# Cross-attention of a decoder layer: scores and maxima two heads at a time, one output bank, a shift of two operations, and input rows normalised on GpSimd

## The chip, the cores and the metric

One Trainium2 chip (trn2), one core of it. The metric is the device time of one launch in microseconds, of which the median of three runs is given. A profiled execution gives the span from the first to the last instruction, and a trace of every engine: PE (TensorE), PEld (its weight loads), DVE (VectorE), ACT (ScalarE), POOL (GpSimd), SP (SyncE).

## The reference

A decoder layer of three stages on x (16 batches, 256 rows, 128 columns), each added to its input: a grouped and partly compressed self-attention, a cross-attention, and a mixture of eight experts of which each row takes two. The change lies in the second stage and in the routing of the third, which runs inside the second:

```
n = (x - mean) / sqrt(var + 1e-5)                 # rows of 128
q = n @ Wq                                        # 16 heads of 8
k, v = split(concat(ctx, n) @ Wkv)                # 64 + 256 = 320 keys
dots = q k^T / sqrt(8); key j > query i + 64 masked
x = x + softmax(dots) @ v @ Wout + bout
gate = softmax(norm(x) @ Wg + bg); the two largest of eight, normalised
```

## The kernel before

The three stages follow each other; the cross-attention runs from about 557 to 1060 us of the span, the experts after it. A batch is two tiles of 128 rows. Rows are on partitions; x stays in SBUF (`x_all`).

A head is worked twice on PE. First as *scores* (`scores_products`, `scores_mask`): queries on partitions and keys in columns, 192 for the first half of the queries and 320 for the second, into a bank of PSUM; the causal mask is added by matmuls with an identity. From these DVE takes two maxima (`dve_max`, L778 and L779), one per half. Four heads are a unit. Per unit DVE clamps the negative maxima (L787), writes them as an fp16 high part (L789) and the rest as a low part (L790) into two extra rows of the queries; PE transposes these (`pe_shift`, L797), DVE copies them to SBUF (`dve_shifted`, L804). Then as *keys* (`keys_products`, `keys_mask`): keys on partitions and shifted queries in columns, so that the maximum is already subtracted; ACT takes the exponential (`act_exp`, L839); `pe_values` (L850) multiplies four heads with the values and with a column of ones. After two units `act_output` copies the sums, `pe_output` (L865) transposes them back into the same bank, and `dve_output` (L876, L878) divides. `tail` multiplies with Wout and adds to x (L902). The scores run six heads ahead (AHEAD = 6).

A head uses 32 of the 128 partitions of `QT` and `KT`, the group h % 4; keys of head h + 1 and scores of head h + 6 are in different groups and are issued in turns (`pe_both`).

The order of each engine is written out by hand in `pe_round`, `dve_round` and `act_round`: two batches (par 0 and 1), 16 heads each, and per head the pieces to be issued. `front` pieces are projections, high and low fp16 parts, and transposes of the next batch's keys (`KS` to `KT`) and queries (`QS` to `QT`, copied by DVE at head 7, L664); `early` pieces are the second next batch's statistics (head 11), normalised rows `h2` and x + bout (head 13, L634 and L640), fp16 parts (heads 14 and 15). `routed` rounds also carry the router of the two batches before: statistics and normalised rows (L147 to L160, DVE), transposes, logits, choice of two, ranks, and on GpSimd gates and scatter of the rows. GpSimd takes the root and reciprocal of the variances (L1110, L288).

The eight banks of PSUM: 0 and 1 scores of even and odd heads, 2 and 3 keys, 4 and 5 output sums of the two halves (`o_bank`), 6 and 7 (`X`, `Y`) projections, transposes and tail. The shift's transposes use bank 1, the router's transposes and logits bank 5, its ranks bank 6.

Of the kernel before, what the change touches and what calls it, by code (L numbers as in the profile page):

```python
# [87 lines left out]
class Router:  # L88
# [67 lines left out]
    def normalise(self, dve, n, half):  # L156
        if half == 0:
            dve.wait_ge(self.rstd_ready.sem, self.rstd_ready.value(n, 1))
        for i in (2 * half, 2 * half + 1):
            last = dve.tensor_scalar(self.rows[:, i, 0, 2:], self.x_tiles(n, i), self.mv[:, i, 0:1],  # L160
                                     self.rstd[:, i:i + 1], ALU.subtract, ALU.mult)
        if half == 1:
            last.then_inc(self.xn_ready.sem, 1)
# [345 lines left out]
class Cross:  # L509
# [12 lines left out]
    def __init__(self, k):  # L522
# [25 lines left out]
        self.s_ready = S("s_ready", H)  # L548
        self.max_done = S("max_done", H, 2)
# [14 lines left out]
        self.shift_step = S("shift_steps", 2)  # L564
        self.tail_step = S("tail_steps", 2, 1)
        self.steps = S("dve_steps", self.DVE_STEPS)
        self.X, self.Y = k.ps[:, 6, :], k.ps[:, 7, :]

    def alloc(self):

        k, sb, H = self.k, self.k.sb, self.HEADS
        self.mem = sb("x_mem", [self.MEM, P], F32)
# [11 lines left out]
        self.mcl = sb("x_mcl", [P, 2, 4, 2], F32)  # L584
# [10 lines left out]

    def o_bank(self, half):
        return self.k.ps[:, 4 + half, :]
# [18 lines left out]
    def dve_early(self, dve, st, b, j):  # L616
# [13 lines left out]
        if j == 13:  # L630
            dve.tensor_copy(self.mem[:, :], k.ctx_all[:, b, :])
            dve.wait_ge(self.rstd_ready.sem, self.rstd_ready.value(b, 1))
            for s in range(2):
                last = dve.tensor_scalar(self.h2[:, s, :], tile(s), self.mv[:, s, 0:1],  # L634
                                         self.rstd[:, s:s + 1], ALU.subtract, ALU.mult)
            last.then_inc(self.h2_ready.sem, 1)

            x = k.x_all[:, bass.ds(k.tile0 + b * 2, 2), :]
            dve.wait_ge(self.h2_ready.sem, self.h2_ready.value(b, 1))
            dve.tensor_tensor(x, x, bc(k.bout_sb[:, :], 1, 2), ALU.add).then_inc(self.bias_added.sem, 1)  # L640
# [5 lines left out]
    def dve_front(self, dve, b, par, j):  # L646
# [15 lines left out]
        if j == 7:  # L662
            dve.wait_ge(self.QT_ps.sem, self.QT_ps.value(b, 1))
            dve.tensor_copy(self.QT[:, par, :, :].rearrange("p g q -> p (g q)"), self.X.bitcast(F16))\  # L664
                .then_inc(self.QT_ready.sem, 1)

    def pe_early(self, pe, b, j, first=False):
        k = self.k
        if j == 14:
# [5 lines left out]
            last = pe.transpose(self.X[:, 0:self.MEM], self.mem[:, :], k.identF[0:self.MEM, 0:self.MEM])  # L675
# [48 lines left out]
    def act_front(self, act, b, par, j, first=False):  # L724
# [19 lines left out]
        if j in (5, 6):  # L744
            half = j - 5
            act.wait_ge(self.KT_ps.sem, self.KT_ps.value(b, half + 1))
            act.copy(self.KT[:, par, 2 * half:2 * half + 2, :].rearrange("p g q -> p (g q)"),
                     (self.Y, self.X)[half].bitcast(F16)[:, 0:6 * P]).then_inc(self.KT_ready.sem, 1)


    def scores_products(self, pe, b, par, h):
# [4 lines left out]
        pe.wait_ge(self.max_done.sem, self.max_done.value(b, h - 1))  # L756
# [3 lines left out]
    def scores_mask(self, pe, h):  # L760

        for at in (64, 384):
            last = pe.matmul(self.s_bank(h)[:, at:at + P], self.k.identB[:, :], self.k.maskq_x[:, :], start=False,  # L763
                             stop=True, skip_group_check=True)
        last.then_inc(self.s_ready.sem, 1)
# [5 lines left out]
    def pe_scores(self, pe, b, par, h):  # L771
        self.pe_multiply(pe, self.scores_products(pe, b, par, h))
        self.scores_mask(pe, h)

    def dve_max(self, dve, b, h):
        dve.wait_ge(self.s_ready.sem, self.s_ready.value(b, h + 1))
# [327 lines left out]
    def gpsimd(self, pool):  # L1104
# [14 lines left out]
        for i in range(1, k.B // 2):  # L1119
            if i * 2 + 2 < k.B:  # L1120
                rstd(i * 2 + 2)
# [1473 lines left out]
```

## Time and profile before

| | us |
|---|---|
| median of 3 runs (1243.86 to 1247.3) | 1246.19 |
| the profiled execution | 1246.47 |
| its span | 1244.6 |
| busy in the span: PE / DVE / ACT / POOL | 1036.7 / 890.7 / 566.0 / 309.4 |

A row of the timeline gives start, duration, engine, line, operation, the tile written and the tiles read, how many such instructions are merged, and in brackets how long the engine had been idle and what released it. L is a line of the kernel as printed above. Groups give total busy us and the mean ns of one instruction, then the idle time before them. PEclk is the granted clock of PE as a share of 2.4 GHz.

### The profile page before, as it was taken

To read this page: it belongs to the slowest core of one execution; us is meant where nothing else is said; L and a number is where in the kernel's file an instruction comes from. 1 tells how busy PE (TensorE), PEld (TensorE's weight loads), DVE (VectorE), ACT (ScalarE), POOL (GpSimd) and SP (SyncE) were. 2 spreads that over 40 slices of the span, in tenths; PEclk is the share of its full clock that TensorE was granted. 3 is DMA by queue.
4 is the path that set the end of the run, shared out by engine and by line. 5 is a ranking of instruction groups with operands and counts; after the bars stand their busy time and mean duration, and the time that the engine had idled before them with its cause. 6 is when DMAs were issued, how large, how long until landed. Compare 5 with 4: busy or idle time off the path is not lost.

```text
span 1244.6 us, 34085 instructions
## 1 busy us (share of the span) xinstructions
PE 1036.7 (83%) x13538; PEld 745.9 (60%) x13538; DVE 890.7 (72%) x3218; ACT 566.0 (45%) x1285; POOL 309.4 (25%) x406
## 2 busy tenths in 40 slices
PE   2589999999999999876888888888788887299991
PEld 1367777777777777653555555555455554199991
DVE  5579999999999998654777777777777764234444
ACT  1245555555555555322555444444445453065550
POOL 6322122222122222000000303131312113345552
PEclk9989999999999999986988888888888887599996
DMA  4000000000000019990000000000000000122225
GB/s 120 1 2 10 2 10 2 11 2 11 2 10 11 2 36 230 206 176 5 2 2 1 19 2 19 1 19 2 19 4 17 8 13 17 41 69 81 76 62 202
DMA packets 61242, 47.47 MB, mean 38 GB/s; under 512 B 6317, under 2 KB 55376, under 8 KB 60576
## 3 DMA queue, kind: packets, MB, share of 16 engines
q1 hardware_dynamic: 56496, 36.71, 13.5%
q0 software_dynamic: 4592, 8.60, 2.1%
q8 instruction: 110, 1.80, 0.6%
q14 instruction: 44, 0.36, 0.1%
HBM read 17.57 MB, written 28.64 MB: 37 GB/s over the span
## 4 chain that ended last, share of the span: by engine, by line
DVE 52%; PE 36%; issue 4%; POOL 2%; ACT 2%; SPq 2%; DMA 2%; POOLq 0%; DVEq 0%; ACTq 0%
PE ps L380 6%; DVE x_mneg L779 4%; PE ps L769 4%; PE ps L687 4%; PE ps L850 4%; DVE x_mneg L778 3%; DVE a_mneg L1619 3%; DVE a_mixm L1745 3%; DVE a_mneg L1622 2%; PE ps L819 2%; PE ps L763 1%; DVE a_mixm L1748 1%; PE ps L368 1%; PE ps L369 1%; PE ps L370 1%
## 5 line engine op out<-in xcount | busy, mean ns | idle before, releaser
L839 ACT ACTIVATE x_E<-ps 128x512 f32<-128x512 f32 x256 | 152.5, 608 | 73.8 <-PE ps L819 71.5
L778 DVE TENSOR_REDUCE x_mneg<-ps 128x1 f32<-128x192 f32 x256 | 90.0, 352 | 101.0 <-PE ps L763 99.9
L769 PE MATMUL ps<-x_QM,x_KT 32*128 32x256 f16 (+2 forms) x768 | 108.1, 251 | 23.5 <-DVE x_QM L804 12.3
L779 DVE TENSOR_REDUCE x_mneg<-ps 128x1 f32<-128x320 f32 x256 | 122.7, 479 | 0.0
L769 PE MATMUL ps<-x_KT,x_QT 24*128 24x192 f16 (+1 forms) x512 | 109.0, 296 | 0.8 <-issue 0.8
L1672 ACT ACTIVATE a_E<-ps 128x512 f32<-128x512 f32 x128 | 77.9, 609 | 57.6 <-PE ps L1664 57.6
L769 PEld LDWEIGHTS ps<-x_QM,x_KT 32*128 32x128 f16 x768 | 55.0, 96 | 64.6 <-DVE x_QM L804 21.0
L480 POOL DMA_INDIRECT expert_rows<-f_ost,f_idu x78 | 76.7, 983 | 66.3 <-DVE f_ost L449 53.0
L1702 ACT COPY a_OT<-ps 128x448 f32<-128x448 f32 x65 | 34.6, 532 | 124.2 <-PE ps L1683 124.2
L1579 POOL TENSOR_TENSOR a_rope<-a_qraw,rope_sb 128x144 f32<-128x144 f32 x32 | 15.9, 497 | 297.0 <-ACT a_sq L1535 297.0
L1664 PE MATMUL ps<-a_QT,a_KT 128*128 128x64 f16 (+2 forms) x1280 | 80.1, 211 | 0.0
L850 PE MATMUL ps<-x_E,x_V 128*10 128x256 f32 (+2 forms) x1560 | 79.2, 342 | 0.8 <-ACT x_E L839 0.8
L819 PE MATMUL ps<-maskk_x,identB 128*128 128x64 bf16 (+1 forms) x768 | 78.0, 214 | 0.0
L763 PE MATMUL ps<-maskq_x,identB 128*128 128x128 bf16 x512 | 76.3, 235 | 0.0
L380 PE MATMUL ps<-W2f,f_h 128*128 x624 | 75.9, 275 | 0.0
L1683 PE MATMUL ps<-a_E,a_V 128*64 128x64 f32 (+2 forms) x1300 | 74.2, 262 | 0.1
L380 PEld LDWEIGHTS ps<-W2f,f_h 128*128 128x128 f32 x624 | 72.7, 192 | 0.4
L1110 POOL TENSOR_TENSOR x_rstd<-x_ve,minus_half 128x2 f32<-128x2 f32 x16 | 11.3, 705 | 247.6 <-DVE x_ve L628 247.6
L446 DVE TENSOR_TENSOR f_o<-ps,b_all 128x256 f32<-128x256 f32 x39 | 16.5, 424 | 72.6 <-issue 64.2
L309 POOL DMA_INDIRECT sorted_rows<-r_rows,r_posu x64 | 62.7, 979 | 20.7 <-issue 20.7
L1664 PEld LDWEIGHTS ps<-a_QT,a_KT 128*128 128x128 f16 x1280 | 67.8, 99 | 0.1
L411 ACT ACTIVATE f_h<-ps,b_sb 128x256 f32<-128x256 f32 x156 | 61.4, 475 | 5.8 <-PE ps L370 1.7
(363 smaller groups left out, 2746.9 us busy)
## 6 DMA issues: line engine op xcount, KB each, us to landing
sorted_rows<-pad_row SPq DMA_DIRECT2D x8, 2080.0 KB, 27.8
f_xs<-sorted_rows SPq DMA_DIRECT2D x39, 130.0 KB, 2.2
f_y<-expert_rows SPq DMA_DIRECT2D x4, 1024.0 KB, 6.1
ffn_raw<-in_L_ffn_W_dram SPq DMA_DIRECT2D x8, 256.0 KB, 2.7
out_dram<-f_y SPq DMA_DIRECT2D x8, 256.0 KB, 5.3
expert_rows<-f_ost,f_idu POOLq DMA_INDIRECT x78
sorted_rows<-r_rows,r_posu POOLq DMA_INDIRECT x64, 2.3
ctx_all<-in_ctx_dram SPq DMA_DIRECT2D x1, 512.0 KB, 6.6
```

The costliest lines, as they stand in the source:

```text
L380: last = pe.matmul(k.ps[:, 6 + g, s * P:(s + 1) * P], self.h32[:, g, c, s * P:(s + 1) * P], w2, start=(c == 0 and s == 0), stop=(c == self ...
L480: pool.indirect_dma_start(k.y_dram[:, :], bass.IndirectOffsetOnAxis(ap=self.idu[:, t % (2 * self.OBUF), s:s + 1], axis=0), self.ost[:, b, ...
L763: last = pe.matmul(self.s_bank(h)[:, at:at + P], self.k.identB[:, :], self.k.maskq_x[:, :], start=False, stop=True, skip_group_check=True)
L769: pe.matmul(out, weights, moving, start=start, stop=False, skip_group_check=True)
L778: dve.tensor_reduce(m[:, 0:1], S[:, 0:192], AX.X, ALU.max, negate=True)
L779: dve.tensor_reduce(m[:, 1:2], S[:, 192:512], AX.X, ALU.max, negate=True)\
L819: last = pe.matmul(self.t_bank(h)[:, at:at + n], self.k.identB[:, :], self.k.maskk_x[:, m:m + n], start=False, stop=True, skip_group_check ...
L839: act.activation(self.E32[:, u % 2, h % 4, :], self.t_bank(h), ACT.Exp).then_inc(self.exp_done.sem, 1)
L850: last = pe.matmul(self.o_bank(half)[32 * j:32 * j + self.VW, (u % 2) * 256 + q0:(u % 2 + 1) * 256], self.V32[:, par, c, 4 * u + j, :], se ...
L1664: last = pe.matmul(T[:, at:at + n], self.KT[:, par, part, k0:k0 + P], self.QT[:, par, h, q0:q0 + n], start=False, stop=(part == 0), skip_g ...
L1672: act.activation(self.E32[:, h, :], self.t_bank(h), ACT.Exp).then_inc(self.exp_done.sem, 1)
L1683: last = pe.matmul(self.O[D * j:D * j + D, w * 256 + q0:w * 256 + q0 + n], self.V32[:, par, o, :], self.E32[:, 2 * p + j, at:at + n], star ...
```

## The change

Scores of two heads (an even one and the next) are issued together with the keys of one head, at even heads; at odd heads keys stand alone. A pair fills both score banks, and one reduction takes a half's maximum for both heads. The shift has two operations, the second of which clamps above and subtracts in one, and stands one head earlier on DVE and PE. Output sums use bank 4 alone (`O`); bank 5 (`Z`) takes the transposes of shift, output and router, with waits that keep them apart. The router's logits go to bank 6 and its ranks to bank 7, and logits, exponentials, choice and ranks are one to two heads later. ACT copies the queries' transposes. GpSimd normalises the batches' rows, adds bout to x, and normalises the router's rows. The context is transposed from where it was loaded, without a copy.

```diff
 class Router:
-    def normalise(self, dve, n, half):
...
+    def normalise(self, pool, n):
+        pool.wait_ge(self.rstd_ready.sem, self.rstd_ready.value(n, 1))
+        for i in range(self.T):
+            last = pool.tensor_scalar(self.rows[:, i, 0, 2:], self.x_tiles(n, i), self.mv[:, i, 0:1],
+                                      self.rstd[:, i:i + 1], ALU.subtract, ALU.mult)
+        last.then_inc(self.xn_ready.sem, 1)
 class Cross:
+        self.O, self.Z = k.ps[:, 4, :], k.ps[:, 5, :]
     def dve_early(self, dve, st, b, j):
-        if j == 13:
-            dve.tensor_copy(self.mem[:, :], k.ctx_all[:, b, :])
...
     def act_front(self, act, b, par, j, first=False):
+        if j == 7:
+            act.wait_ge(self.QT_ps.sem, self.QT_ps.value(b, 1))
+            act.copy(self.QT[:, par, :, :].rearrange("p g q -> p (g q)"), self.X.bitcast(F16))\
+                .then_inc(self.QT_ready.sem, 1)
     def scores_products(self, pe, b, par, h):
-        pe.wait_ge(self.max_done.sem, self.max_done.value(b, h - 1))
+        if h % 2 == 0:
+            pe.wait_ge(self.max_done.sem, self.max_done.value(b, h // 2))
-    def dve_max(self, dve, b, h):
+    def dve_max(self, dve, b, p):
+        dve.wait_ge(self.s_ready.sem, self.s_ready.value(b, p + 1))
+        S, m = self.k.ps[:, 0:2, :], self.mneg[:, (p // 2) % 2, 2 * (p % 2):2 * (p % 2) + 2, :]
+        dve.tensor_reduce(m[:, :, 0], S[:, :, 0:192], AX.X, ALU.max, negate=True)
+        dve.tensor_reduce(m[:, :, 1], S[:, :, 192:512], AX.X, ALU.max, negate=True)\
             .then_inc(self.max_done.sem, 1)
     def dve_shift(self, dve, st, b, par, u):
-        st.done(dve.tensor_scalar(self.mcl[:, w], self.mneg[:, w], CLAMP, -CLAMP, ALU.min, ALU.max))
-        st.done(dve.tensor_copy(rows[:, :, :, 24], self.mcl[:, w]))
-        dve.tensor_tensor(rows[:, :, :, 25], self.mcl[:, w], rows[:, :, :, 24], ALU.subtract)\
+        st.done(dve.tensor_scalar(rows[:, :, :, 24], m, CLAMP, -CLAMP, ALU.min, ALU.max))
+        dve.scalar_tensor_tensor(rows[:, :, :, 25], m, CLAMP, rows[:, :, :, 24], ALU.min, ALU.subtract)\
             .then_inc(self.m_ready.sem, 1)
     def pe_both(self, pe, keys, scores):
-        self.pe_multiply(pe, (K[0], S[0], K[1], S[1], K[2]))
+        A, B = (self.scores_products(pe, b, par, i) for i in (h, h + 1))
+        self.pe_multiply(pe, (K[0], A[0], B[0], K[1], A[1], B[1], K[2]))
     def pe_output(self, pe, b, half):
+        if half == 0 or b + 1 == self.k.B:
+            pe.wait_ge(self.QM_ready.sem, self.QM_ready.value(b, 4))
+        else:
+            pe.wait_ge(self.QM_ready.sem, self.QM_ready.value(b + 1, 2))
     def pe_round(self, pe, i, routed):
-                if scores[0] < self.k.B:
+                if h % 2 == 0 and scores[0] < self.k.B:
                     self.pe_both(pe, keys, scores)
                 elif keys[0] < self.k.B:
                     self.pe_keys(pe, *keys)
-                if h % 4 == 2:
...
+                if h % 4 == 1:
+                        if h == 5:
+                            pe.wait_ge(self.at_ready.sem, self.at_ready.value(b - 1, 2))
+                        if h == 13:
+                            pe.wait_ge(self.at_ready.sem, self.at_ready.value(b, 1))
+                        self.pe_shift(pe, nb, npar, nh // 4)
...
     def dve_round(self, dve, sts, i, routed):
-                if h % 4 == 1 and nb < self.k.B:
+                if h % 4 == 0 and nb < self.k.B:
                     self.dve_shift(dve, shift_st, nb, npar, nh // 4)
...
+                    if h == 9:
+                        r.shift(dve, i - 1, self.X)
+                    if h == 11:
+                        r.pick_two(dve, i - 1)
                     if h == 14:
+                        r.positions(dve, i - 1, self.Y)
     def gpsimd(self, pool):
+        def early(b):
...
+            for s in range(2):
+                last = pool.tensor_scalar(self.h2[:, s, :], tile(s), self.mv[:, s, 0:1],
+                                          self.rstd[:, s:s + 1], ALU.subtract, ALU.mult)
+            last.then_inc(self.h2_ready.sem, 1)
+            pool.wait_ge(self.h2_ready.sem, self.h2_ready.value(b, 1))
+            pool.tensor_tensor(x, x, bc(k.bout_sb[:, :], 1, 2), ALU.add).then_inc(self.bias_added.sem, 1)
             r.pool_rstd(pool, i - 1)
+            r.normalise(pool, i - 1)
+            if i * 2 + 3 < k.B:
+                early(i * 2 + 3)
             r.pool_gates(pool, i - 1)
```

## Rows read from the trace of the kernel before

**Rows 1.** The page: shares of the chain that ended last, by engine.
```profile
DVE 52%; PE 36%; issue 4%; POOL 2%; ACT 2%; SPq 2%; DMA 2%; POOLq 0%; DVEq 0%; ACTq 0%
```
**Rows 2.** Timeline of DVE: ends of two odd batches; start us, duration, engine, line.
```profile
688.08 0.41 DVE L902 TENSOR_TENSOR x_all<-x_all,ps 128x256 f32<-128x256 f32 x1
...
747.82 0.41 DVE L902 TENSOR_TENSOR x_all<-x_all,ps 128x256 f32<-128x256 f32 x1
```
**Rows 3.** Stretch of 64 us: length, busy of five engines, clock, DMA share, GB/s.
```profile
678.00:742.00 64.00, 54.44 (x711) 35.03 (x711) 47.57 (x193) 31.64 (x72) 12.50 (x18) 0.87 0.03 10
```
**Rows 4.** Waits of PE from 629 to 1000: total us, times, longest; first and last.
```profile
PE ps L797 <- DVE x_QS L790: 30.7, 37, 1.6
...
PE ps L687 <- DVE x_XTlo L643: 1.6, 10, 0.2
```
**Rows 5.** Stretches of 1 us, columns as in rows 3.
```profile
702.00:703.00 1.00, 0.43 (x8) 0.23 (x5) 0.93 (x4) 1.00 (x5) 0.96 (x1) 1.00 0.20 67
...
727.00:728.00 1.00, 1.00 (x9) 0.64 (x6) 0.00 (x0) 0.00 (x0) 0.00 (x0) 0.50 0.00 0
```
**Rows 6.** Timeline of PE: two waits near the end of an even batch.
```profile
719.57 0.26 PE L769 MATMUL ps<-x_QM,x_KT 32*128 32x256 f16 x1 [0.71 <-DVE x_mneg L779]
...
721.92 0.28 PE L797 MATMUL ps<-ident,x_QS 128*128 128x128 f16 x2 [1.63 <-DVE x_QS L790]
```
**Rows 7.** Timeline of PE: output; keys with scores, then values; keys alone, then values.
```profile
703.59 0.61 PE L865 MATMUL ps<-identF,x_OT 128*128 128x128 f32 x4
...
704.89 0.27 PE L769 MATMUL ps<-x_QM,x_KT 32*128 32x256 f16 x1
...
705.54 1.06 PE L850 MATMUL ps<-x_E,x_V 128*10 128x256 f32 x24
...
1046.06 0.39 PE L769 MATMUL ps<-x_QM,x_KT 32*128 32x256 f16 x3
...
1046.60 1.06 PE L850 MATMUL ps<-x_E,x_V 128*10 128x256 f32 x24
```
**Rows 8.** DVE reductions by shape: count, busy us, mean ns, idle before them.
```profile
L779 DVE TENSOR_REDUCE x_mneg<-ps 128x1 f32<-128x320 f32 x231 | 110.7, 479 | 0.0
L778 DVE TENSOR_REDUCE x_mneg<-ps 128x1 f32<-128x192 f32 x231 | 81.2, 351 | 89.0 <-PE ps L763 88.6
...
L1619 DVE TENSOR_REDUCE a_mneg<-ps 128x4 f32<-128x512 f32 x64 | 44.0, 687 | 7.6 <-PE ps L1612 7.1
...
L1622 DVE TENSOR_REDUCE a_mneg<-ps 128x2 f32<-128x384 f32 x64 | 35.0, 548 | 0.0
```
**Rows 9.** Timeline of DVE: the last maximum ahead of the wait in rows 6.
```profile
720.73 0.48 DVE L779 TENSOR_REDUCE x_mneg<-ps 128x1 f32<-128x320 f32 x1
```
**Rows 10.** Timeline of DVE: around the choice of two; around output and statistics.
```profile
685.42 0.19 DVE L790 TENSOR_TENSOR x_QS<-x_mcl,x_QS 128x8 f16<-128x8 f32 x1
...
687.22 0.28 DVE L804 COPY x_QM<-ps 128x256 f16<-128x256 f16 x1
...
716.60 0.35 DVE L778 TENSOR_REDUCE x_mneg<-ps 128x1 f32<-128x192 f32 x1
...
718.68 0.35 DVE L778 TENSOR_REDUCE x_mneg<-ps 128x1 f32<-128x192 f32 x1
```
**Rows 11.** ACT copies by shape, self-attention stage; columns as in rows 8.
```profile
L1554 ACT COPY a_QT<-ps 128x1024 f16<-128x1024 f16 x32 | 30.9, 1015 | 8.4 <-PE ps L1464 8.3
```
**Rows 12.** GpSimd by shape, self-attention stage; columns as in rows 8.
```profile
L1579 POOL TENSOR_TENSOR a_rope<-a_qraw,rope_sb 128x144 f32<-128x144 f32 x32 | 15.9, 497 | 297.0 <-ACT a_sq L1535 297.0
```
**Rows 13.** Timeline at the start of the stage: GpSimd and DVE.
```profile
559.30 1.80 POOL L1114 MEMSET x_E<- 128x2048 f32 x1
559.38 1.86 DVE L634 TENSOR_SCALAR x_h<-x_all,x_mv,x_rstd 128x128 f32<-128x128 f32 x2 [0.79 <-POOL x_rstd L1110]
```
**Rows 14.** The line of the first shift operation: ns least, median, most.
```profile
L787 DVE TENSOR_SCALAR x_mcl<-x_mneg x64: 170/171/353, 576.6 to 1042.8; 128x8 f32<-128x8 f32 x64
```
**Rows 15.** Timeline of DVE at the stage's end: the last router rows.
```profile
1060.38 1.11 DVE L160 TENSOR_SCALAR r_rows<-x_all,r_mv,r_rstd 128x128 f32<-128x128 f32 x4 [3.23 <-POOL r_rstd L288]
```

More of the change, by code:

```diff
@@ L755, in scores_products, with scores_mask @@
             pe.wait_ge(self.QT_ready.sem, self.QT_ready.value(b, 1))
[L756 removed]
+        if h % 2 == 0:
+            pe.wait_ge(self.max_done.sem, self.max_done.value(b, h // 2))
         return [(S[:, at:at + n], self.QT[r, par, u, q0:q0 + P], self.KT[r, par, u, 0:n], at == 0)
                 for at, n, q0 in ((0, 192, 0), (192, 320, P))]
[L760 to L764, printed above, removed]
+    def scores_mask(self, pe, p):
+        for h in (2 * p, 2 * p + 1):
+            for at in (64, 384):
+                last = pe.matmul(self.s_bank(h)[:, at:at + P], self.k.identB[:, :], self.k.maskq_x[:, :], start=False,
+                                 stop=True, skip_group_check=True)
         last.then_inc(self.s_ready.sem, 1)
@@ L849, in pe_values @@
             for j in range(4):
-                last = pe.matmul(self.o_bank(half)[32 * j:32 * j + self.VW, (u % 2) * 256 + q0:(u % 2 + 1) * 256],
+                last = pe.matmul(self.O[32 * j:32 * j + self.VW, (u % 2) * 256 + q0:(u % 2 + 1) * 256],
                                  self.V32[:, par, c, 4 * u + j, :], self.E32[:, u % 2, j, at:at + n],
@@ L920, in tensor @@
         one = self.k.one_row
-        for half in range(2):
-            for at in range(0, 512, P):
-                last = pe.matmul(self.o_bank(half)[:, at:at + P], one[:, :], one[:, :], start=(at == 0), stop=True,
-                                 skip_group_check=True)
+        for at in range(0, 512, P):
+            last = pe.matmul(self.O[:, at:at + P], one[:, :], one[:, :], start=(at == 0), stop=True,
+                             skip_group_check=True)
         last.then_inc(self.pv_done.sem, self.pv_done.credit - 1)
@@ L929, in tensor @@
         pe.wait_ge(self.k.consts_ready, 6)
-        for h in range(self.AHEAD):
-            self.pe_scores(pe, 0, 0, h)
-            if h == 3:
+        for p in range(self.AHEAD // 2):
+            self.pe_scores(pe, 0, 0, p)
+            if p == 1:
                 self.pe_shift(pe, 0, 0, 0)
@@ L960, in pe_round @@
                     self.pe_keys(pe, *keys)
-                if h % 4 == 2:
-                    nb, npar, nh = self.head(b, par, h + 2)
-                    if nb < self.k.B:
-                        self.pe_shift(pe, nb, npar, nh // 4)
+                if routed and par == 1 and h == 14:
+                    pe.wait_ge(r.shift_ready.sem, r.shift_ready.value(i - 1, 1))
+                if routed and par == 0 and h == 0 and i > 1:
+                    pe.wait_ge(r.pos_ready.sem, r.pos_ready.value(i - 2, 1))
                 if more:
@@ L992, in vector @@
         tail_st = Steps(dve, self.tail_step)
-        for j in (11, 13, 15):
+        for j in (11, 15):
             self.dve_early(dve, st, 0, j)
@@ L997, in vector @@
         self.dve_early(dve, st, 1, 11)
-        for h in range(self.AHEAD):
-            self.dve_max(dve, 0, h)
-            if h == 3:
+        for p in range(self.AHEAD // 2):
+            self.dve_max(dve, 0, p)
+            if p == 1:
                 self.dve_shift(dve, shift_st, 0, 0, 0)
                 self.dve_shifted(dve, 0, 0)
-        self.dve_early(dve, st, 1, 13)
         self.dve_early(dve, st, 1, 15)
@@ L1076, in scalar @@
         r.act_rows(act, r.rounds - 1)
-        r.act_x32(act, r.rounds - 1, self.o_bank(1))
+        r.act_x32(act, r.rounds - 1, self.Z)
         r.act_exp(act, r.rounds - 1)
```

132 lines of the change are left out of this document (51 added, 81 removed).

## The prediction

> **What bounds the kernel now.** I read the chain of waits first: its two big shares are DVE and PE, so neither engine alone sets the end; they hand work to each other [rows 1]. Then the batch ends of the cross-attention stage, by the addition that closes a batch (L902): a routed round of two batches takes 59.74 us, and there are seven of them and one without routing [rows 2]. A 64 us stretch shows PE busy for 54.44, DVE for 47.57, at a granted clock of 0.87 [rows 3]. What a round costs beyond its work lies in two places. First, PE idles: the eight lines of PE's waits between 629 and 1000 us sum to 58.4 us, the largest being the transposes of the shift rows, which wait for the third shift operation (30.7), the last 1.6 [rows 4]; over 371/59.7 = 6.2 rounds that is 9.4 us a round. Second, the clock: 0.87 between the levels 2.4 and 1.2 GHz means 26% at the lower, 15.5 us of a round; with PE busy 85% of it and half of that extra, 6.6 us a round. Near the end of a batch PE stands still while DVE does statistics, input rows and shift (waits of 0.71 and 1.63 us before 719.57 and 721.92 [rows 6]); microseconds later the clock is 0.50, through the projections, while a shorter lull, 0.43 busy from 702, is followed by no fall [rows 5]. So a round is about 43.7 us of work at full clock, 9.4 idle, 6.6 of slow clock.
>
> **Part by part.** I lay out a batch at full clock, head by head, in the order of the new loops.
>
> *Scores of two heads with one head's keys; the other keys alone.* Keys and scores of one head take 0.65 from start to start, keys alone 0.54 [rows 7]. The difference, 0.11, is the scores' masks: the products ran beside the keys' free of charge, in another row group. If the second head's hide as well, the pair's slot is 0.65 + 0.11 = 0.76; if not at all, it costs like a head alone, 0.65 + 0.54 = 1.19. No row has three groups; I take 0.82, near the first, since the first head hid wholly. With the odd head's keys 1.36 stands for 2 x 0.65 = 1.30: +0.06 a pair, +1.0 a round (0 to +6.9).
>
> *Maxima of two heads.* Two instructions of 351 and 479 ns a head become two a pair, of 384 and 640 columns. The first has its like, 548; for the second, 512 columns took 687, so 128 columns cost 139 and 640 take 827 [rows 8]. Instructions overlap by about 0.08, so 1.33 us a pair becomes 1.2; 1 us a batch less DVE. But both banks now belong to one pair: PE may write the next pair only after the last maximum. From a pair's start: 0.82, a hand-over of 0.1, 1.28 of maxima, 0.14 back: 2.34 us. Where PE's other work between two pairs is below 2.34 - 0.82 = 1.52, it now stalls. That work is, with values 1.0 and an output 0.6 [rows 7]: after head 2, output and keys, 1.1: stall 0.42; after 10 the same, 0.42; after 6, keys, query transposes and the tail's first part, 1.28 with ten transposes counted as in the output: 0.24 (none in routed odd batches, where the router's transposes stand there); after 0 and 8 none. After 4, the key transposes wait for the low parts of keys and queries, which now follow 1.2 of maxima and the shift: 0.93.
>
> *Shift in two operations, one head earlier.* The old chain from the last maximum's start, 720.73, to PE's transposes, 721.92, is 1.19 us [rows 6, 9]; one operation less takes 0.2 off it, and PE has another head's keys, sometimes values, in between. The 9.4 us of old stalls thus mostly go. What is late next is the shift at head 13: before its maxima DVE has tail, output and statistics. The last two take 718.68 - 716.60 less a 0.67 pair of maxima, 1.42 [rows 10], and the tail 0.33, its 0.41 less the overlap [rows 2]. Maxima of heads 18 and 19 then start 3.88 after the pair at head 10, PE's transposes come 1.79 later, at 5.67, while PE arrives at 4.66: stall 1.0. In routed odd batches the choice of two experts (687.22 - 685.42 = 1.8, 1.7 of it its own) now stands before these maxima too [rows 10]: 2.7. In even batches the router's second statistics (1.1, from 718.68 and its pair to 0.27 before 720.73 [rows 9, 10]) delay head 14's pair: 0.58 at the next batch's start; in odd ones 0.32. Stalls: 0.42 + 0.93 + 0.24 + 0.42 + 1.0 + 0.58 = 3.6 in an even batch, 0.42 + 0.93 + 0.42 + 2.7 + 0.32 = 4.8 in an odd one, 8.4 a round against 9.4: -1.0.
>
> *Query copy to ACT.* 1.02 us there by a copy of the same shape [rows 11]; it lies after head 7's exponential, and the next keys that need an exponential come 1.5 us after. Cost nothing; if that cover went, 0.3 a batch.
>
> *Rows normalised by GpSimd.* Nothing of it is in the trace. A two-input operation on 144 columns took 497 ns there [rows 12], a DVE pass 0.28 (four in 1.11 [rows 15]); I take 0.45 a tile (0.3 to 1.0). The input rows are then ready 2 us after the statistics, before PE's transposes at head 14; at 1.0 they would be 0.5 late. DVE loses 1.2 us a batch and the router's 0.5. These DVE savings are in the layout already.
>
> *What GpSimd does to DVE.* At 559.3 a GpSimd fill of 1.80 us ran, and the DVE pass beside it took 1.86 for two tiles, where four take 1.11 [rows 13, 15]; the shift's first operation lies between 170 and 353 ns [rows 14]. So SBUF-to-SBUF operations of DVE wait while GpSimd works. New GpSimd work, 1.75 us a batch, falls on head 12's shift: I take 0.4 a batch, +0.8 a round; at worst each of its two operations waits a whole 0.85, 1.7 a batch, 3.4 a round. The Trainium skill, "SBUF — State Buffer", section "Who interferes with whom", says the shared port pair is an exclusive lock held for the whole instruction, and that reductions never take it: it speaks against moving row work to GpSimd beside shift operations, and spares the maxima. The trace agrees for the fill (1.80 beside 1.86); by the rule alone the sum would have up to the 3.4 instead of 0.8.
>
> *One output bank, router's banks and waits.* Output transposes wait for the shift copy in the shared bank, which DVE makes as the first thing of that head, before PE is through the pair: nothing. Values wait for ACT's copy, made three heads earlier: nothing. Router logits, ranks and their waits stand two heads later; only the end feels it (below).
>
> *Clock.* The idle stretch at head 13 shrinks in even batches from 2.3 us [rows 6] to about 1.4 with the lock, closer to the lull that let the clock stand; in odd routed batches 2.7 stays. I count the even batch's slow work as halved, and the odd one's as shortened because it starts with head 14's pair: 4.0 a round for 6.6, -2.6. Bounds: 0 and -6.6.
>
> *Round:* +1.0 - 1.0 + 0.8 - 2.6 = -1.8; over 7.7 rounds (the last lacks a successor) -14. *Start:* the first rows no longer sit behind the fill, -0.9, and in the prologue the second batch's rows no longer follow six heads' maxima on DVE, about -1.5. *End:* after the last router round's statistics and GpSimd's root, DVE normalises four tiles in 1.11 [rows 15]; the root waits for the scatter before it; now the scatter follows ranks two heads of 0.54 later, +1.6 with its gates, and GpSimd needs 4 x 0.45 and a row addition, +0.9: +2.5. Total -14. The profiled execution took 1246.47 us (span 1244.6), the median of three is 1246.19, so no correction: 1232 us.
>
> **Rivals.** *A, the clock holds:* even batches no longer fall, and odd ones only briefly. For it: the lull at 702 without a fall [rows 5]; against: two stalls of 1.0 and 0.58 within 4 us. A further 2.6 a round: 1232 - 20 = 1212. *B, the idle time only moves:* the clock falls in every batch as before and the term of 2.6 is nothing: 1232 + 20 = 1252 at full loss, about 1246 when half of it goes. For it: the new stalls sum to nearly the old, and DVE is busy beside each. *C, slower:* the second head's products do not hide, because three row groups share what two filled. Its price: at a pair slot of 1.07 instead of 0.82, the round is 4 us longer, over 7.7 rounds 31: 1263; it decides from a slot of 0.93 on, where the gain is gone. For it: in the trace two groups together have taken up all the time of one. *D, the pair buys no time:* maxima of 640 columns take as long as two of 320 (0.96): +0.13 a pair, 2.1 a round, 1248.
>
> **How the numbers follow.** Forecast, 1222 to 1240: 0.42. A, below 1222: 0.20. B and D, 1240 to 1253: 0.20. C, above 1253: 0.18. What a measurement can tell from no change is 0.3%, 3.7 us: below 1242.5 faster, above 1249.9 slower. Of the 0.20 of B and D, 0.04 fall below 1242.5, 0.12 within, 0.04 above. So faster 0.66, same 0.12, slower 0.22. The range 1209 to 1258 leaves out some of A and most of C; the forecast's own is 1222 to 1240.
>
> **What would show it.** Right: L902's rounds near 58 us; a pair slot near 0.82; maxima of 0.55 and 0.83 us; waits of PE for the last maximum after heads 2 and 10, and for the key parts at head 5; the shift's wait below 15 us in all outside head 13; a mean clock of 0.91 or more in the same stretch. Wrong: a clock still at 0.87 (then the gain fails), a pair slot above 0.93, GpSimd tiles above 0.8 us, or shift operations that last 0.5 us and more.

## The result, and the profile after

The changed kernel takes 1214.89 us (median of 4, 1211.44 to 1218.06) against 1245.84; the ratio is 0.9761, interval 0.9745 to 0.9778. It is 31 us faster, where 14 were forecast. The profiled launch took 1217.64 us, span 1215.9 (1244.6 before).

The chain's shares by engine, now less of DVE and more of PE than in [rows 1]:

```profile
DVE 46%; PE 38%; issue 5%; ACT 5%; POOL 2%; SPq 2%; DMA 1%; POOLq 0%; DVEq 0%; ACTq 0%
```

The timeline of DVE, ends of four odd batches (start us, duration, engine, line), to be read as [rows 2]:

```profile
674.05 0.41 DVE L893 TENSOR_TENSOR x_all<-x_all,ps 128x256 f32<-128x256 f32 x1
727.69 0.41 DVE L893 TENSOR_TENSOR x_all<-x_all,ps 128x256 f32<-128x256 f32 x1
...
784.65 0.41 DVE L893 TENSOR_TENSOR x_all<-x_all,ps 128x256 f32<-128x256 f32 x1
...
842.54 0.41 DVE L893 TENSOR_TENSOR x_all<-x_all,ps 128x256 f32<-128x256 f32 x1
```

The first pair is a round of 53.64 us, the second of 57.89; before, rounds took 58.1 to 59.8, most of them 59.7. Both kinds do the same work: they differ in the clock. So I split the stretch from the second of these additions to the fifteenth, 13 batches, in three. First the whole stretch, length, busy time of PE, PEld, DVE, ACT, POOL, clock, DMA share, GB/s; of the kernel before:

```profile
629.96:1015.38 385.42, 323.11 (x4239) 205.94 (x4235) 286.65 (x1167) 187.89 (x434) 75.45 (x109) 0.87 0.03 10
```

and of the changed kernel:

```profile
622.95:982.46 359.51, 301.35 (x4234) 205.07 (x4234) 243.43 (x817) 198.38 (x448) 123.95 (x172) 0.90 0.03 11
```

Idle is length less PE's busy time. Clock loss is busy time times (1 - granted clock), summed over stretches of 0.5 us; the rest is work at full clock. (Work reads up to 7 us higher where the clock hardly falls. One reason shows in the slots of the changed kernel: a pair in front of the projections took 0.68 us at full clock (708.71) and 1.16 at half (763.05), 1.7 times as long and not twice. So the clock loss is read somewhat too high, and the work too low by as much.)

```profile
708.71 0.26 PE L754 MATMUL ps<-x_QM,x_KT 32*128 32x256 f16 x1 [0.50 <-ACT x_E L826]
...
709.39 0.27 PE L666 MATMUL ps<-xw_hi,x_XThi 128*128 128x256 f16 x1
...
763.05 0.37 PE L754 MATMUL ps<-x_QM,x_KT 32*128 32x256 f16 x1 [0.60 <-DVE x_mneg L765]
...
764.21 0.42 PE L666 MATMUL ps<-xw_hi,x_XThi 128*128 128x256 f16 x1
```

The same split for every run, in us, with the median of its launches:

| kernel | median | 13 batches | idle | work | clock loss |
|---|---|---|---|---|---|
| before | 1245.8 | 385.4 | 62.3 | 275.6 | 47.5 |
| changed | 1214.9 | 359.5 | 58.2 | 267.8 | 33.5 |
| e1 changed, again | 1213.3 | 360.5 | 57.9 | 268.0 | 34.6 |
| e2 wait for context back | 1215.7 | 362.1 | 57.9 | 267.9 | 36.4 |
| e3 second head behind | 1211.7 | 362.2 | 57.7 | 268.5 | 36.0 |
| e4 all rows on VectorE | 1218.9 | 372.0 | 58.3 | 267.9 | 45.8 |
| e5 scores apart | 1269.8 | 402.5 | 44.5 | 306.8 | 51.2 |
| e6 choice, statistics moved | 1174.0 | 324.1 | 41.4 | 274.3 | 8.4 |
| e7 low parts first | 1199.5 | 353.8 | 49.8 | 267.3 | 36.7 |
| e8 before, no wait for context | 1235.0 | 382.7 | 61.0 | 275.9 | 45.8 |
| e9 combined | 1163.8 | 319.7 | 31.3 | 273.5 | 15.0 |
| e10 input rows on VectorE | 1222.6 | 370.9 | 58.0 | 267.5 | 45.5 |
| e11 router rows on VectorE | 1209.1 | 363.9 | 58.3 | 267.6 | 38.0 |
| e12 four maxima | 1218.8 | 361.7 | 64.8 | 269.5 | 27.3 |
| e13 statistics moved | 1181.8 | 330.9 | 45.5 | 272.2 | 13.3 |
| e14 choice moved | 1199.0 | 352.8 | 53.0 | 269.8 | 29.9 |
| e15 combined, router rows on VectorE | 1164.1 | 319.9 | 31.2 | 273.9 | 14.9 |

PE's waits from 629 to 980 (us in all, times, longest), to be held against [rows 4]:

```profile
PE ps L782 <- DVE x_QS L775: 23.8, 12, 2.9
PE ps L685 <- DVE x_QS L642: 11.5, 13, 1.0
PE ps L754 <- ACT x_E L826: 10.2, 25, 0.7
PE ps L754 <- DVE x_mneg L765: 9.8, 20, 0.6
PE ps L754 <- DVE x_QM L789: 1.3, 4, 0.3
```

The shift's 37 waits are 12, all at head 13. Two of them on PE's timeline, an even batch and an odd one:

```profile
706.20 0.27 PE L782 MATMUL ps<-ident,x_QS 128*128 128x128 f16 x2 [1.03 <-DVE x_QS L775]
...
733.23 0.27 PE L782 MATMUL ps<-ident,x_QS 128*128 128x128 f16 x2 [2.94 <-DVE x_QS L775]
```

They were forecast at 1.0 and 2.7. With the long one the clock fell every time; with the short one it fell in three of six even batches.

PE's slots: a pair before the output, a pair before the values, keys alone before the tail, to be held against [rows 7]:

```profile
712.56 0.28 PE L754 MATMUL ps<-x_QM,x_KT 32*128 32x256 f16 x1
712.56 0.39 PE L754 MATMUL ps<-x_KT,x_QT 24*128 24x192 f16 x4
...
712.89 0.29 PE L804 MATMUL ps<-maskk_x,identB 128*128 128x64 bf16 x3
713.01 0.39 PE L748 MATMUL ps<-maskq_x,identB 128*128 128x128 bf16 x4
713.24 0.61 PE L856 MATMUL ps<-identF,x_OT 128*128 128x128 f32 x4
...
715.08 0.39 PE L754 MATMUL ps<-x_KT,x_QT 24*128 24x192 f16 x4
...
715.85 1.06 PE L837 MATMUL ps<-x_E,x_V 128*10 128x256 f32 x24
...
724.42 0.39 PE L754 MATMUL ps<-x_QM,x_KT 32*128 32x256 f16 x3
724.75 0.29 PE L804 MATMUL ps<-maskk_x,identB 128*128 128x64 bf16 x3
724.87 0.69 PE L886 MATMUL ps<-Wout_sb,x_aT 128*128 128x128 f32 x4
```

0.68, 0.77 and 0.45 us. In the kernel before, a head with keys and scores took 0.65 in front of the values [rows 7] and 0.56 in front of the tail:

```profile
712.85 0.28 PE L769 MATMUL ps<-x_QM,x_KT 32*128 32x256 f16 x1
...
713.41 0.66 PE L895 MATMUL ps<-Wout_sb,x_aT 128*128 128x128 f32 x4
```

Over all slots that lie wholly at full clock, without the waits behind them, a pair takes 0.733 (84 slots) and keys alone 0.561 (81), together 1.294; a head with keys and scores before took 0.671 (153 slots), two of them 1.342.

DVE's maxima, as in [rows 8] (busy us, mean ns):

```profile
L765 DVE TENSOR_REDUCE x_mneg<-ps 128x2 f32<-128x640 f32 x128 | 104.2, 814 | 0.0
L764 DVE TENSOR_REDUCE x_mneg<-ps 128x2 f32<-128x384 f32 x128 | 71.2, 557 | 77.2 <-PE ps L748 76.0
```

0.56 and 0.81 us, forecast 0.55 and 0.83. GpSimd's new rows (first line the input's, second the router's):

```profile
L1109 POOL TENSOR_SCALAR x_h<-x_all,x_mv,x_rstd 128x128 f32<-128x128 f32 x32 | 25.2, 792 | 1.7
L159 POOL TENSOR_SCALAR r_rows<-x_all,r_mv,r_rstd 128x128 f32<-128x128 f32 x32 | 24.9, 788 | 0.0
```

0.79 us a tile, where 0.45 was taken from bounds of 0.3 to 1.0.

### The profile page after: what moved, and what is told of

It is laid out like the page before. It is cut to its first block, busy times and chain, and to the rows that moved or that the text cites. A ratio compares the mean times of both kernels' runs of the same rounds, so it can differ in the third digit from the quotient of the medians.

```text
span 1215.9 us, 33747 instructions
## 1 busy us (share of the span) xinstructions
PE 1013.7 (83%) x13530; PEld 745.8 (61%) x13530; DVE 832.4 (68%) x2786; ACT 578.8 (48%) x1301; POOL 372.1 (31%) x486
## 4 chain that ended last, share of the span: by engine, by line
DVE 46%; PE 38%; issue 5%; ACT 5%; POOL 2%; SPq 2%; DMA 1%; POOLq 0%; DVEq 0%; ACTq 0%
PE ps L378 6%; PE ps L754 5%; DVE x_mneg L765 4%; PE ps L837 4%; DVE a_mneg L1625 3%; PE ps L666 3%; DVE a_mixm L1751 3%; PE ps L804 3%; DVE a_mneg L1628 2%; PE ps L748 2%; DVE x_mneg L764 2%; ACT x_E L826 2%; DVE a_mixm L1754 2%; PE ps L366 1%; PE ps L367 1%
## 5 line engine op out<-in xcount | busy, mean ns | idle before, releaser
L764 DVE TENSOR_REDUCE x_mneg<-ps 128x2 f32<-128x384 f32 x128 | 71.2, 557 | 77.2 <-PE ps L748 76.0
L1678 ACT ACTIVATE a_E<-ps 128x512 f32<-128x512 f32 x128 | 77.9, 609 | 57.7 <-PE ps L1670 57.7
L765 DVE TENSOR_REDUCE x_mneg<-ps 128x2 f32<-128x640 f32 x128 | 104.2, 814 | 0.0
L1708 ACT COPY a_OT<-ps 128x448 f32<-128x448 f32 x65 | 34.6, 532 | 122.2 <-PE ps L1689 122.2
L789 DVE COPY x_QM<-ps 128x256 f16<-128x256 f16 x64 | 18.6, 291 | 68.3 <-PE ps L782 68.3
L837 PEld LDWEIGHTS ps<-x_E,x_V 128*10 128x10 f32 x1560 | 39.5, 98 | 38.2 <-issue 16.9
```

The costliest lines, as they stand in the source:

```text
L764: dve.tensor_reduce(m[:, :, 0], S[:, :, 0:192], AX.X, ALU.max, negate=True)
L765: dve.tensor_reduce(m[:, :, 1], S[:, :, 192:512], AX.X, ALU.max, negate=True)\
L837: last = pe.matmul(self.O[32 * j:32 * j + self.VW, (u % 2) * 256 + q0:(u % 2 + 1) * 256], self.V32[:, par, c, 4 * u + j, :], self.E32[:, u ...
L1678: act.activation(self.E32[:, h, :], self.t_bank(h), ACT.Exp).then_inc(self.exp_done.sem, 1)
```

## The experiments

**Once more.** e1 is the changed kernel.

> The changed kernel as it is. Theory 1, the clock decides from launch to launch how much of the gain is seen: its times fall into two groups, near 1211.5 us and near 1218 us, as the first four launches did (mean granted clock 0.923 and 0.896 in two of them), and the group with the higher clock is the faster one. Theory 2, the spread of 6.6 us is scatter of the measurement: the times lie evenly around 1215 and the mean clock says nothing about them.

Measured: 1209.75 to 1215.91 in five launches, no two groups. The mean clock of a launch (0.924 in the two fastest, 0.905 in the slowest) says less than it seems. The profiled launch of the result (0.896) and that of e1 (0.924) are 8 us apart and differ by 1 us over the 13 batches. What sets them apart is the clock in the last two batches, 0.56 against 0.94 (the launch of the result first, columns as above), with some 3 us the other way elsewhere:

```profile
982.46:1024.75 42.29, 38.16 (x367) 23.07 (x367) 18.83 (x75) 15.24 (x28) 11.47 (x18) 0.56 0.03 8
```

```profile
982.12:1013.07 30.95, 25.72 (x367) 16.80 (x367) 19.03 (x75) 15.04 (x28) 9.42 (x15) 0.94 0.02 7
```

And 38 us at 1.2 GHz in the first 63 us of the result's launch, which e1's does not have, did not show in its time: the addition that closes its first self-attention batch came at 93.9 us, that of e1 at 96.2.

**The pair's products.** e3 and e5 change the order in `pe_both`:

```diff
-        self.pe_multiply(pe, (K[0], A[0], B[0], K[1], A[1], B[1], K[2]))
+        self.pe_multiply(pe, (K[0], A[0], K[1], A[1], K[2]))     # e3
+        self.pe_multiply(pe, B)
-        self.pe_multiply(pe, (K[0], A[0], B[0], K[1], A[1], B[1], K[2]))
-        self.keys_mask(pe, keys[2])
+        self.pe_multiply(pe, K)                                  # e5
+        self.keys_mask(pe, keys[2])
+        self.pe_multiply(pe, (A[0], B[0], A[1], B[1]))
```

> The changed kernel, but at even heads the second head's score products are issued behind the keys and the first head's products, not in turns with them; masks and maxima as they were. Theory 1, the second head's products hide wholly beside the keys (slot of a pair 0.68 to 0.77 us, as the trace after shows, where 0.82 was forecast): now 512 columns more stand alone, 0.21 us a pair at full clock, 128 pairs, 27 to 33 us with the slow stretches: 1242 to 1248 us. Theory 2, TensorE has slack beside the maxima and hides the products whether in turns or not: less than 8 us, below 1223.

> The changed kernel, but at even heads the keys and their masks are issued first and the products of the two heads' scores behind them: the masks, which use all 128 rows, stand between, so that no score product can run beside a key product (two heads' products still beside each other). The last experiment but one (the second head's products behind the keys, without masks between) cost nothing, 1211.7 us. Theory 1, products in different groups of 32 rows run side by side whatever their order, and that is why a pair's slot came out at 0.71 us on average where 0.82 was forecast: apart, a pair costs the 0.21 to 0.33 us of the score products more, 128 pairs: 27 to 42 us, 1240 to 1257 us. Theory 2, the pair's rate is set by VectorE's maxima and the bank's hand-over, TensorE has slack: below 1225 us.

Measured: e3 1211.71 (ratio to before 0.9731, 0.9709 to 0.9752; e1's is 0.9746): nothing. e5 1269.75 (1.0222, 1.0187 to 1.0257), 56 us more than e1, above its range. e3's miss is instructive: the wrong half was its premise, that products stand alone once they are not in turns. In e3 they still stand next to products of another group of rows. In e5 a mask stands between, and a pair at full clock grows from 0.68 to 1.10 us:

```profile
706.46 0.39 PE L754 MATMUL ps<-x_QM,x_KT 32*128 32x256 f16 x3
706.78 0.29 PE L804 MATMUL ps<-maskk_x,identB 128*128 128x64 bf16 x3
707.00 0.39 PE L754 MATMUL ps<-x_KT,x_QT 24*128 24x192 f16 x4
707.33 0.40 PE L748 MATMUL ps<-maskq_x,identB 128*128 128x128 bf16 x4
707.56 0.61 PE L857 MATMUL ps<-identF,x_OT 128*128 128x128 f32 x4
```

The work of 13 batches rises by 38.8 us, 0.37 a pair. Of the 0.42 us that the pair shown grew by, 0.33 is the score products' own time (707.00 to 707.33); the key masks took 0.22 to the next product, where they took 0.12 to the next masks. So the second head's two products (512 columns) are free beside keys, in either order tried; e5 is what rival C feared, and costs about what it said (1263). The Trainium skill, "TensorEngine Tiling (Array Packing)", section "Key Properties", says that different tiles work independently and that a change of tiling mode drains the array; the first agrees with e3, and the drain would explain the rest of e5's cost, though no run isolates it.

**The rows.** e4 gives all rows back to VectorE, e10 the input rows and the bias, e11 the router's:

```diff
+        if j == 13:                                              # e4, e10: VectorE
+            for s in range(2):
+                last = dve.tensor_scalar(self.h2[:, s, :], tile(s), self.mv[:, s, 0:1],
+                                         self.rstd[:, s:s + 1], ALU.subtract, ALU.mult)
...
+            dve.tensor_tensor(x, x, bc(k.bout_sb[:, :], 1, 2), ALU.add).then_inc(self.bias_added.sem, 1)
+                    if h == 14:                                  # e4, e11: VectorE
+                        r.normalise(dve, i - 1, 0)
+                    if h == 0:
+                        r.normalise(dve, i - 1, 1)
```

> The changed kernel, but the input rows, the addition of the bias and the router's rows are again VectorE's (input rows at head 13, the router's at head 14 and 0), GpSimd has the roots alone. Theory 1, the move to GpSimd is a gain: VectorE's 1.0 us at head 13 and 1.1 us of router rows a round come back, partly in idle time of VectorE; 0.5 to 1.0 us a batch slower, 8 to 15 us, less 2 us at the end of the stage: 1221 to 1228 us. Theory 2, the move is worth nothing, since VectorE idles at head 13 and GpSimd's port and its 0.79 us a tile take back what is saved: 1210 to 1216 us.

> The changed kernel, but the input rows and the bias alone are VectorE's again (head 13); the router's rows stay with GpSimd. With both back the time was 1218.9 us, 5 above the changed kernel, the idle time of TensorE in 13 batches the same (58.4 against 57.9 us) and the loss to the slow clock 45.8 against 34.6. Theory 1, the input rows are the part that counts, since their 1.0 us lies on VectorE at head 13, next to the stall that makes the clock fall: 1217 to 1222 us, clock falls in every batch. Theory 2, the router's rows count, or neither does by itself: 1211 to 1216 us.

> The changed kernel, but the router's rows alone are VectorE's again (two tiles at head 14 of the even batch, two at head 0 of the odd one); the input rows stay with GpSimd. Theory 1, VectorE's 0.55 us at heads 14 and 0 delay the maxima of head 14's pair and the low part of the input, near the stall at head 13: the clock falls in nearly every batch, 1217 to 1222 us less 2 us at the end of the stage. Theory 2, these heads have room: 1209 to 1214 us, the 2 us at the end gained.

Measured: e4 1218.90 (0.9786, 0.9774 to 0.9799), between its two ranges; e10 1222.60 (0.9832, 0.9811 to 0.9852), theory 1; e11 1209.08 (0.9713, 0.9695 to 0.9730), theory 2. The input rows are the part that counts, and within the 13 batches they count through the clock alone: in e10 idle (58.0) and work (267.5) are the changed kernel's, the clock loss is 45.5, nearly the 47.5 of before. In an even batch of e10 PE has these waits:

```profile
763.68 0.27 PE L791 MATMUL ps<-ident,x_QS 128*128 128x128 f16 x2 [1.02 <-DVE x_QS L784]
...
765.21 0.44 PE L662 MATMUL ps<-identF,x_h 128*128 128x128 f32 x2 [0.49 <-DVE x_h L627]
```

The second is new: VectorE is late with the rows, and the clock fell in all six even batches (765 to 773 here). With GpSimd making them it fell in three of six in the result's launch and in four in e1's; in e11 it fell in all six again, but in three of them for 3.4 us only. The router's rows on GpSimd are worth nothing or less: e11 is 4 us below e1, the intervals just apart, and e4, which has both kinds of rows back, is 4 us below e10.

**VectorE's work ahead of head 13.** e6 moves the statistics and the choice, e13 the statistics alone, e14 the choice alone (with the ranks, one head later):

```diff
-        if j == 11:                   # statistics, e6 and e13
+        if j == 9:
             st.start(b)
-                    if h == 11:       # choice, e6 and e14
+                    if h == 12:
                         r.pick_two(dve, i - 1)
```

> The changed kernel, but VectorE makes the choice of two experts behind head 12's shift instead of ahead of its maxima (ranks one head later on TensorE), and the next rows' statistics at head 9 instead of 11. Theory 1, the stall at head 13 is what makes the clock fall: the wait of TensorE for the shift goes from 2.94 to about 1.2 us in odd batches and from 1.03 to below 0.3 in even ones, 2.4 us a round, 16 us over all; and the falls of the clock, 4.6 to 5.3 us a round in the changed kernel, become rarer by half or more, another 16 us and over: 1165 to 1195 us. Theory 2, the moved work delays the shifted copy and head 14's maxima instead, and the clock falls as before: 1200 us and above.

> The changed kernel, but only the next rows' statistics stand at head 9 instead of 11; the choice of two experts stays ahead of head 12's maxima. Both moved gave 1174 us and 8.4 us of loss to the slow clock in 13 batches, where the changed kernel has 33.5 to 34.6. Theory 1, each fall of the clock follows that batch's own stall at head 13: even batches' stall goes from 1.03 to 0.4 us and their falls vanish, odd batches' stall shortens by the statistics alone, from 2.94 to about 2, and they fall as before (6.8 us slow each): loss 20 to 23 us, 1190 to 1200 us. Theory 2, the long stall of the odd batch makes both fall: loss above 30, 1203 to 1208 us from the idle time alone.

> The changed kernel, but only the choice of two experts stands behind head 12's shift; the statistics stay at head 11. Theory 1, each fall follows its own stall: odd batches' stall goes from 2.94 to about 1.2 us, like the even ones' 1.03, and both kinds fall sometimes, as even batches do in the changed kernel: loss 15 to 30 us, idle 9 less, 1190 to 1203 us. Theory 2, a stall of 1.0 us is too short to matter by itself: no falls, 1175 to 1185 us.

Measured: 1174.04 (0.9439, 0.9424 to 0.9454), 1181.77 (0.9496, 0.9476 to 0.9516) and 1199.02 (0.9629, 0.9614 to 0.9644). Stretches of e6, e13 and e14 (columns as above), one fence each:

```profile
623.05:947.15 324.10, 282.69 (x4235) 195.10 (x4234) 237.35 (x811) 198.47 (x448) 123.12 (x171) 0.97 0.04 12
```

```profile
622.69:953.59 330.90, 285.41 (x4235) 197.55 (x4234) 237.81 (x811) 198.62 (x448) 122.95 (x171) 0.96 0.04 12
```

```profile
623.99:976.76 352.77, 299.75 (x4234) 202.99 (x4234) 243.43 (x818) 198.39 (x448) 124.23 (x172) 0.91 0.03 11
```

The clock goes from 0.90 to 0.97, 0.96 and 0.91. In e6, which is its theory 1, the wait at head 13 is 0.39 in both kinds of batch, an even one and an odd one here:

```profile
698.21 0.27 PE L782 MATMUL ps<-ident,x_QS 128*128 128x128 f16 x2 [0.39 <-DVE x_QS L775]
...
722.68 0.27 PE L782 MATMUL ps<-ident,x_QS 128*128 128x128 f16 x2 [0.39 <-DVE x_QS L775]
```

In e13 the odd batch's wait is 1.79 (726.58), the even one's 0.39:

```profile
726.58 0.27 PE L782 MATMUL ps<-ident,x_QS 128*128 128x128 f16 x2 [1.79 <-DVE x_QS L775]
```

Even batches of routed rounds no longer fall at all; every odd one does, for 3.4 to 6.8 us at 1.2 GHz. In e14 the odd batch's wait shrank to 1.03, but the ranks now wait for the choice right behind it, and odd batches fall as before, even ones now and then:

```profile
734.28 0.27 PE L782 MATMUL ps<-ident,x_QS 128*128 128x128 f16 x2 [1.03 <-DVE x_QS L775]
736.29 0.19 PE L239 MATMUL ps<-r_macc,all_ones 128*128 128x32 bf16 x1 [0.96 <-DVE r_m L184]
```

So a batch's fall goes with its own waits at heads 13 to 15 and not with its neighbour's, theory 1 of e13; e13 did better than its 1190, as the odd falls shortened too. The wait at head 13 does not decide alone: in e6, at 0.39, one even batch and four odd ones still fell, for 3.4 us each, and the odd ones also wait 0.64 us for the ranks. What tips these is open.

**The other wait, and all together.** e7:

```diff
+                if h == 4 and b + 1 < self.k.B:      # ahead of the maxima
+                    self.dve_front(dve, b + 1, 1 - par, h)
```

> The changed kernel, but at head 4 VectorE writes the low parts of keys and queries ahead of that head's maxima and shift, not behind them. Theory 1, the wait of TensorE at head 5 (0.86 us, once a batch) goes, and nothing takes its place, since the shift is needed only behind the key transposes: 15 x 0.8 = 12 us, 1201 us, and less if the clock then holds in more batches. Theory 2, the maxima, 0.7 us later, hold back the pair at head 6 or the shift's transposes: the wait moves, 1210 to 1216 us.

> The changed kernel with the two edits that gained, together: statistics at head 9, the choice behind head 12's shift, low parts ahead of head 4's maxima; besides, ranks behind the early transposes of head 14, and the last router round's rows on VectorE (1.1 us there, 3.1 on GpSimd). Theory 1, the stalls add up and the clock holds: 1174 less 15 x 0.8 for the low parts, 7 x 0.6 for the ranks and 2 for the last rows: 1155 to 1160 us. Theory 2, without the wait at head 5 another engine is late there (ScalarE's exponentials, 0.5 to 0.7 us), or the clock falls elsewhere: 1165 to 1175 us.

> The combined version (1163.8 us), and all router rows on VectorE, as in the kernel before; input rows stay with GpSimd. Theory 1, what held for the changed kernel holds here (1209.1 against 1213.3 us with these rows back on VectorE): 1158 to 1161 us, 2 us of the former gain being in the combined version already. Theory 2, heads 14 and 0 have no room now that the stalls are short: 1164 us and above.

Measured: e7 1199.53 (0.9626, 0.9612 to 0.9639): PE's wait for key parts is gone from the list of waits, idle down 8.1 us in 13 batches, clock loss 2 us up: theory 1. e9 1163.77 (0.9345, 0.9331 to 0.9360), the fastest, 81 us below the kernel before and 51 below the changed one, but between its theories: idle fell 10 us below e6, and 6.6 of them came back as clock loss: nine of twelve batches fall, for 3.4 us each, with the same wait of 0.39 at head 13 as in e6. e15 1164.14 (0.9355, 0.9342 to 0.9367): in the range of theory 2, but idle and clock loss are e9's; the router's rows may lie on either engine.

**Maxima.** e12 replaces the two reductions of `dve_max` by four.

> The changed kernel, but each pair of heads takes four maxima (192 and 320 columns, one head each) and not two of 384 and 640. Four take 1.33 us from start to start by the rows of before, the two 1.28 (0.47 and 0.81). Theory 1, the wide maxima save little: the bank is handed back 0.05 to 0.1 us later, twice or three times a batch, 2 to 5 us: 1214 to 1219 us. Theory 2, their 0.05 us tips the clock at head 13 as well: 1220 us and above.

Measured: 1218.84 (0.9810, 0.9778 to 0.9842), launches from 1211 to 1225. PE's idle time rises by 7 us in 13 batches; the profiled launch has less clock loss than the changed kernel, others seem to have more. 5 us is all that the wide maxima seem worth; which theory holds stays open.

**Setup.** e2 puts VectorE's wait for the context back, e8 takes wait and copy out of the kernel before:

```diff
+        dve.wait_ge(self.ctx_loaded, 16)             # e2, end of vector_later
-        dve.wait_ge(self.ctx_loaded, 16)             # e8
-            dve.tensor_copy(self.mem[:, :], k.ctx_all[:, b, :])
```

> The changed kernel, but VectorE again waits in the first batch of the self-attention until the context is loaded (the copy of the context stays away, and TensorE keeps its own wait). Theory 1, this wait is the part that the prediction left out: the first addition that closes a self-attention batch (93.9 us in the changed kernel, 100.1 in the kernel before) comes 1.8 to 6 us later, and the launch takes 1217 to 1221 us. Theory 2, those 6.2 us are chance (VectorE operations of 3.89 us beside GpSimd in the kernel before): the first addition stays at 94 us within 1 us, and the time at 1215.

> The kernel before with one edit of the change: the context is transposed from where it was loaded, VectorE neither copies it nor waits for its loading. Theory 1, this is why the changed kernel's stages begin 4 to 6 us earlier (end of the self-attention at 550.6 to 553.5 us in five profiled launches, 557.0 before): the self-attention ends at 551 to 554 us and the launch takes 1239 to 1242 us. Theory 2, it is another thing, as the wait put back into the changed kernel cost nothing (first addition at 96.4 us there, 96.2 without): ends at 556 to 558 us, 1243 to 1246 us less 0.2 us a batch for the copy.

Measured: e8 1235.02 (0.9922, 0.9907 to 0.9937), the self-attention ending at 550.8 us and not 557.0; 6.2 of its 10 us lie there, the way of theory 1 and more than it put, and 2.7 in the 13 batches, where the copy is gone. e2 1215.67 (0.9746, 0.9713 to 0.9779), first addition at 96.4: 0.2 to 2.5 us later than in the fourteen profiled launches of the changed kernel and its variants without it (93.9 to 96.2), which settles neither theory. The wait itself is real, 1.83 us on VectorE before (second row: an operation of 8 columns, 3.89 us):

```profile
28.68 1.06 DVE L1351 TENSOR_TENSOR a_rope<-a_qraw,rope_sb 128x288 f32<-128x288 f32 x2 [1.83 <-DMA ctx_all<-in_ctx_dram]
...
38.94 3.89 DVE L1382 TENSOR_SCALAR a_kcg<-a_kc 128x8 f16<-128x8 f32 x1
```

and 2.01 in e2, where other operations are long:

```profile
29.02 0.93 DVE L1357 TENSOR_TENSOR a_rope<-a_qraw,rope_sb 128x288 f32<-128x288 f32 x2 [2.01 <-DMA ctx_all<-in_ctx_dram]
...
36.07 2.49 DVE L1379 TENSOR_TENSOR a_QS<-a_qn,a_QS 128x512 f16<-128x512 f32 x1
```

So up to 2 us belong to the wait; the remaining 4 may go with which of VectorE's operations meets GpSimd's, as the long ones suggest; no run isolates that.

## Why the prediction was wrong

The sign and most of the mechanisms were right, the size was not. Step by step, a round (13 batches are 6.5 rounds):

- *Pair slots, the step that failed.* The sum put the pair's slot at 0.82 and so +0.06 on a pair, though with the second head's products hidden it would be 0.76 and nothing on a pair. They were hidden: in front of the values, where 0.65 was read for a head, a pair took 0.77, which is 0.12 more, and in front of the tail keys alone took 0.45 where a head had taken 0.56, which is 0.11 less: an even trade. Over all slots it was better than even: two of before are 1.342, a pair with keys 1.294. That is -0.05 a pair, -0.8 a round, where +1.0 was put. The prediction read its 0.65 and 0.54 from one slot each, both in front of the values, and other successors and waits make other lengths; which of them gave the 0.05 is not taken apart. The 1.8 is most of the 2.2 by which the round was missed (-4.0 measured, -1.8 forecast), 14 of 17 us over 7.7 rounds. The second head's products cost nothing (e3, e5), its masks 0.12 where 0.11 was put.
- *Idle.* Forecast 9.4 to 8.4 and +0.8 for GpSimd's lock; measured 9.6 to 8.95, -0.6 where -0.2 was put. Single waits came near: 0.42 as 0.49, 0.93 as 0.88, 1.0 as 1.03, 2.7 as 2.94. Where ScalarE was late and not the maxima (25 waits, 10.2 us) the engine was wrong and the size right; none of these waits lies behind the copy of the queries, which cost nothing, as forecast.
- *Clock.* Forecast -2.6; measured 7.3 to 5.2, -2.1 (the mean clock is 0.90, where 0.91 or more was named as a sign of being right), and in e10, with the input rows back, nearly all of it is lost again (7.0). Since the clock loss is read too high, some of the -2.1 is work. The time lies in rival A's interval (below 1222), but A's way, even batches that hold, came only half true: three of six.
- *GpSimd.* 0.79 a tile, where 0.45 was put, was just under the 0.8 that I had named as a sign against. The shift's first operation takes 185 ns in the median, 393 at most, at 732.46 for instance, where GpSimd works on the bias:

```profile
732.09 0.72 POOL L1115 TENSOR_TENSOR x_all<-x_all,bout_sb 128x256 f32<-128x256 f32 x1
732.46 0.39 DVE L774 TENSOR_SCALAR x_QS<-x_mneg 128x8 f16<-128x8 f32 x1
```

Eleven of its 64 runs took 0.24 us or more, all beside work of GpSimd; in the kernel before and in e4, with the rows on VectorE, it was one. The lock is there [rows 13, 14], as the Trainium skill, "SBUF — State Buffer", section "Who interferes with whom", has it, and small: over the stage the shift's two operations lost 2.6 us, 0.3 a round where 0.8 was put. The rest of the forecast of that part was right for the input rows and wrong for the router's, which gain nothing.
- *Other matmuls* ended 0.4 a round earlier; not forecast.
- *Start:* -2.4 forecast within the stage, -0.5 measured; but 6.4 us came ahead of it in the profiled launch (3.5 to 6.4 in all fourteen), from an edit whose effect in the setup I had not costed (e8).
- *End:* +2.5 forecast, +6.3 measured in the profiled launch (+5.2 in e1's), 4.3 of it between the last two additions, where the clock stood at 0.50; in e1 that part is 0.5 us shorter than before. Behind them GpSimd's four tiles take 3.12 us, where VectorE's took 1.11 [rows 15], and the scatter ahead of them ends 1 us later: 3 us, near the forecast. With the router's rows back on VectorE the stretch from the last addition to the end is 3.2 us shorter (e11 191.7, e1 194.9). PE's timeline there, with the wait for the rows:

```profile
1033.94 1.12 PE L225 MATMUL ps<-identF,r_rows 128*128 128x128 f32 x4 [9.23 <-POOL r_rows L159]
```

In the profiled launches these sum to -28.1 for the 15 intervals, -6.9 ahead of them and +6.3 behind: the span's -28.7.

## What to carry to other kernels

Read a slot's length by what follows it, and over all its rows, before two slots are added. Where an engine idles just before its clock falls, work moved out of that one place can be worth twice: e13's single moved piece of about 1 us a batch gave 32 us, since the clock then fell less. After a change of order, read the list of waits again: two places in it, the shift at head 13 and the key parts at head 5, led to the edits that took another 51 us off (e9).

## What the runs showed of the hardware

Products in three groups of 32 rows ran in the time of one: seven products took 0.33 us from the first to the masks (712.56 to 712.89), three of one group 0.33 (724.42 to 724.75), and in e5 four of two groups 0.33 (707.00 to 707.33). Full-height masks put between keys and scores cost 0.37 us a pair (e5). Falls of the clock made equal work differ by 4.2 us a round (53.64 with one fall of 6.8 us, 57.89 with falls of 10.2 and 6.8), and 0.49 us of wait more, behind one of 1.02, went with a fall in all six even batches (e10) where the changed kernel had three or four. A slot of small matmuls lengthened by 1.7 and not by 2 when the clock halved (0.68 to 1.16).
